# An image normalisation, attention and wide convolution kernel: the value phase in half turns, each with one tile's taps beside the tile before's projection

**Profile.** One profiled execution on the slowest core, in us unless ns is written; L12 is line 12 of the kernel. 1 busy time (PEld: TensorE's weight loads), 2 busy tenths in 40 slices (PEclk: granted clock), 3 DMA queues, 4 the chain that ended last, 5 costly groups with the idle time before them and its releaser, 6 DMA issues. The chain is left out here.

```text
span 6797.8 us, 225471 instructions
## 1 busy us (share of the span) xinstructions
PE 5864.5 (86%) x87058; PEld 4889.2 (72%) x87058; DVE 3961.9 (58%) x7448; ACT 2975.6 (44%) x6260; POOL 1844.8 (27%) x1682
## 2 busy tenths in 40 slices
PE   1898889887998899888998799888988899977777
PEld 0786668766886678766876688667876687767777
DVE  6555566456655665556555665566656664555565
ACT  0443344333443344334433344334433443447777
POOL 7003620164004510362005500451026200641111
PEclk9998999999998999999999899999999999989998
DMA  6884578655974589566865588458945785559998
GB/s 149 209 219 139 160 186 222 162 158 164 224 202 134 159 210 222 142 175 174 223 159 172 157 222 211 138 154 207 228 141 164 187 226 139 145 167 299 303 296 269
DMA packets 1067135, 1293.70 MB, mean 190 GB/s; under 512 B 109616, under 2 KB 875776, under 8 KB 1036032
## 3 DMA queue, kind: packets, MB, share of 16 engines
q1 hardware_dynamic: 1041152, 1187.92, 65.1%
q0 software_dynamic: 25600, 100.67, 5.1%
HBM read 774.16 MB, written 514.22 MB: 190 GB/s over the span
## 5 line engine op out<-in xcount | busy, mean ns | idle before, releaser
L792 PE MATMUL bank<-bands,space 128*128 128x96 f16 x57024 | 2641.4, 210 | 218.8 <-DMA space<-yv_scratch 133.0
L792 PEld LDWEIGHTS bank<-bands,space 128*128 128x128 f16 x57024 | 2571.9, 100 | 279.4 <-issue 183.7
L1094 DVE TENSOR_TENSOR space<-bank,space 128x512 f16<-128x512 f32 (+1 forms) x1280 | 882.3, 689 | 715.8 <-ACT space L639 714.1
L639 ACT ACTIVATE space<-bank 128x512 f16<-128x512 f32 (+1 forms) x1280 | 766.9, 599 | 930.6 <-PE bank L782 593.3
L1108 DVE TENSOR_TENSOR rows_sp<-bank,rows_sp 128x384 f16<-128x384 f32 x1056 | 578.7, 557 | 877.6 <-ACT rows_sp L654 874.7
L654 ACT ACTIVATE rows_sp<-bank 128x384 f16<-128x384 f32 x1056 | 514.1, 491 | 1167.7 <-PE bank L792 1165.5
L782 PE MATMUL bank<-xa_hi,w 128*128 (+2 forms) x2560 | 781.2, 387 | 115.6 <-DVE xb L1087 79.4
L592 POOL MEMSET space<- 128x384 f32 x8 | 3.3, 418 | 3009.3 <-DVE m L1175 3009.3
L583 POOL TENSOR_TENSOR sq<-space 128x384 f32<-128x384 f32 x512 | 497.3, 971 | 1168.4 <-ACT space L673 1120.2
L782 PE MATMUL bank<-xb,w 128*128 (+2 forms) x2560 | 773.7, 384 | 0.6 <-issue 0.6
L1469 ACT ACTIVATE mixed_out<-bank,shift,t_sd 128x128 f32<-128x128 f32 x1536 | 555.2, 476 | 174.4 <-PE bank L1451 103.0
(11 more groups left out here) (149 smaller groups left out, 8092.6 us busy)
## 6 DMA issues: line engine op xcount, KB each, us to landing
space<-y_scratch SPq DMA_DIRECT2D x176, 1560.0 KB, 8.1
y_scratch<-space SPq DMA_DIRECT2D x768, 260.0 KB
space<-yv_scratch SPq DMA_DIRECT2D x176, 780.0 KB, 6.2
stage<-in_x SPq DMA_DIRECT2D x480, 256.0 KB, 3.9
zin<-z_scratch SPq DMA_DIRECT2D x64, 1536.0 KB, 8.0
out<-mixed_out POOLq DMA_DIRECT2D x64, 1536.0 KB, 8.9
z_scratch<-space SPq DMA_DIRECT2D x168, 576.0 KB, 4.9
stage<-in_x SPq DMA_DIRECT2D x736, 128.0 KB, 4.9
```

Of the source, the lines that this page charges most:

```text
L639: nc.scalar.activation(ystage[0:m, t, :, 0, 1:1 + W], rows(bank[0:m, :]), ACT.Copy).then_inc(y_hi, 1)
L792: last = nc.tensor.matmul(bank[:, i * BAND:(i + 1) * BAND], tile[:, g_in + i, y_low, dx:dx + W], bands[:, w_low, g_band + i, dx, :], start ...
L1094: nc.vector.tensor_tensor(ystage[0:m, t, :, 1, 1:1 + W], rows(bank[0:m, :]), ystage[0:m, t, :, 0, 1:1 + W], ALU.subtract).then_inc(y_split, 1)
```

**Starting point.**

| | before |
|---|---|
| time, median of 3 | 6817.98 us (6809.89 to 6823.52) |
| profiled execution | 6799.46 us, span 6797.8 us |
| granted TensorE clock, mean | 0.953 |
| PE busy | 5864.5 us, 86% |
| DVE busy | 3961.9 us, 58% |
| ACT busy | 2975.6 us, 44% |
| POOL busy | 1844.8 us, 27% |
| HBM read and written | 774.16 MB and 514.22 MB |

**Task.**

```python
# x: (8, 192, 128, 128) fp32; 4 heads of 48 channels
x = x + L0(group_norm(x))
x = x + L1(group_norm(x))          # group_norm: 32 groups, no affine part

def L0(x):
    qkv = einsum('bchw,oc->bohw', x, w_qkv)            # pointwise, 192 -> 576
    qkv = depthwise_conv_3x3(qkv, w_dw, padding='SAME')
    q, k, v = split(qkv, 3, axis=1)                    # reshaped to (b, heads, 48, h*w)
    q, k = l2norm(q, axis=-1), l2norm(k, axis=-1)
    attn = softmax(einsum('bhcn,bhdn->bhcd', q, k) * temperature)
    out = einsum('bhcd,bhdn->bhcn', attn, v)
    return einsum('bchw,oc->bohw', out, w_proj)

def L1(x):                                             # depthwise over the height, wrapped
    x_cat = concatenate([x, x[:, :, :, :-1]], axis=-1)
    kernel = weights[:, :, :, arange(128) * 16 // 128]
    return conv(x_cat, kernel, padding='VALID', groups=192) + bias
```

**Modification.** The value phase becomes a pipeline of half turns, one tile each. TensorE interleaves the three banks of taps of a tile with the three output pairs of the tile before it; the third transpose of a tile is moved behind the next tile's first bank of taps, and the first two lie between pointwise units. ScalarE and VectorE follow that order. SyncE issues the load of the second tile (s = 1) for the next turn in the middle of the turn, and each store of z half a turn later. In `z_pair` the waits on `z_split` and `z_summed` stand behind the first of its two copies; the low half of z is, as before, made from the fp32 copy in SBUF. The quads are divided anew: the queries and keys run four quads ahead (five before), the values six; in the query-and-key phase the load of the next turn's second tile is issued after the third slot's stores (after the second's before), and the value phase takes four quads of the next image (five before). In the diff, removed bodies that stand in the kernel above are left out.

```diff
-EARLY = 5
+EARLY_Q, EARLY_V, EARLY_S = 4, 6, 5
...
 def q_slot(it, i, late):
...
+    if late and it * PER + EARLY_Q + i >= LOADS:
+        more = [EARLY_S] if it == ITERS - 1 and i == PER - 1 else []
+        return [(n, t, Q_SET[(n * NV + t) % 3]) for n in early(it, i) + more for t in range(NQ, NB)]
+    return [(it * PER + EARLY_Q + i, t, Q_SET[t]) for t in range(NQ)]
+def v_units(it, s):
+    last = isinstance(it, int) and it == MAIN - 1
+    every = [(it * PER + EARLY_V + i, t, V_SET[(i * NV + t) % 3])
+             for i in range(PER - 1 if last else PER) for t in range(NQ, NB)]
+    return every[s * 3:s * 3 + 3]
+def ahead_units(it, s):
+    made = {(MAIN, 0): (), (MAIN, 1): (0,), (MAIN + 1, 0): (1,), (MAIN + 1, 1): (2, 3)}[it, s]
+    return [(n, t, V_SET[(t + 1) % 3]) for n in made for t in range(NQ)]
+def ahead_quads(it, s):
+    return {(MAIN, 0): (0, 1), (MAIN, 1): (2,), (MAIN + 1, 0): (3,), (MAIN + 1, 1): (4,)}[it, s]
+def before(it, s):
+    return (it, 0) if s else (it - 1, 1)
...
-        return LOADS if isinstance(it, int) and it == MAIN else it * PER + EARLY + 2 * s
+        return LOADS if isinstance(it, int) and it == MAIN else it * PER + 5 + 2 * s
     def q_refill(b, u, i, late, ahead):
         it = turn(u)
...
+        if not late and not (isinstance(it, int) and it == MAIN - 1 and i > 0):
+            after_norm(b, quad(u, EARLY_Q + 1 + i)[0])
+            load(b, quad(u, EARLY_Q + 3 + i), 3)
+        elif not late and ahead:
+            after_norm(b, quad(u, EARLY_Q + 1 + i)[0])
+            load(b + 1, quad((0, 0), i - 1), 2)
         elif late and ahead:
             for n in early(it, i):
                 after_stats(b + 1, n)
                 load(b + 1, quad((0, 0), n + 2), 2)
...
+    def v_refill(b, u, i):
+        after_stats(b + 1, quad(u, EARLY_S + i)[0])
+        if isinstance(turn(u), int) and turn(u) == MAIN - 1 and i > 0:
+            load(b + 1, quad((0, 0), i - 1), 3)
         else:
-            after_stats(b + 1, quad(u, EARLY + i)[0])
-            if isinstance(it, int) and it == MAIN - 1 and i > 0:
-                load(b + 1, quad((0, 0), i - 1), 3)
-            else:
-                load(b + 1, quad(u, EARLY + 2 + i), 2)
+            load(b + 1, quad(u, EARLY_S + 2 + i), 2)
...
         if final:
             load_values(b, 0, 1, 4)
-        else:
-            load_tile(b, it + 1, 1, rows_for(it, 1))
         store_y(b, q_slot(it, 2, late))
         q_refill(b, u, 2, late, ahead)
-
...
+    def v_main(b, u, ahead, first=False):
         it = turn(u)
...
+        load_values(b, it + 1, 0, rows_for(it, 0))
         if ahead:
...
+            v_refill(b, u, 0)
+        if not first:
+            store_z(b, *before(it, 0), PAIRS_T)
+        store_y(b, v_units(it, 0))
+        load_values(b, it + 1, 1, rows_for(it, 1))
         if ahead:
-            v_refill(b, u, 1, late)
-        if work:
-            store_y(owner, v_slot(it, 2, late))
+            v_refill(b, u, 1)
+        store_z(b, *before(it, 1), PAIRS_T)
         if ahead:
-            v_refill(b, u, 2, late)
-        if not final:
-            load_values(b, it + 1, 1, rows_for(it, 1))
-        store_z(b, it, 1, pairs_in(1, final))
+            v_refill(b, u, 2)
+        store_y(b, v_units(it, 1))
+    def v_late(b, it, ahead):
+        for s in range(2):
+            if it < ITERS - 1:
+                load_values(b, it + 1, s, LOADS)
+            store_z(b, *before(it, s), PAIRS_T)
+            if ahead:
+                if it == ITERS - 1 and s:
+                    sp.wait_ge(v_full, 2 * BANKS_V + (b + 1) * TILES * BANKS_V)
+                    settled(sp)
+                    load_tile(b + 1, 0, 0, 2)
+                store_y(b + 1, ahead_units(it, s))
+                for n in ahead_quads(it, s):
+                    after_norm(b + 1, n)
+                    load(b + 1, quad((0, 0), n + 2), 3)
...
         act.wait_ge(acc_full, pair + 1)
         if rp == 0:
             act.wait_ge(z_stored, 16 + (b * TILES + it * 2 + s) * 16)
-        act.wait_ge(z_split, pair + 1)
-        act.wait_ge(z_summed, pair + 1)
         nc.scalar.activation(z_out[:, :, 2 * rp:2 * rp + 2, 0, :].rearrange("p g r c -> p r g c"),
                              z_bank(s, rp)[:, 0:2 * C].rearrange("p (r g c) -> p r g c", r=2, c=CG),
                              ACT.Copy, scale=1.0 / UP ** 2)
+        act.wait_ge(z_split, pair + 1)
+        act.wait_ge(z_summed, pair + 1)
         nc.scalar.activation(zf[:, rp, :], z_bank(s, rp)[:, 0:2 * C], ACT.Copy,
                              scale=1.0 / UP ** 2).then_inc(z_copied, 1)
...
+    def values(b, it, s, first=False):
+        for q in range(BANKS_V):
+            value_high(b, it, s, q)
+            if not first:
+                z_pair(b, *before(it, s), q)
+    def v_main(b, u, first=False):
         it = turn(u)
...
+        for s in range(2):
+            values(b, it, s, first and s == 0)
+            y_high(b, v_units(it, s))
+    def v_late(b, it, ahead):
+        for s in range(2):
+            if ahead and it == MAIN and s == 0:
+                value_high(b, it, s, 0)
+                z_pair(b, *before(it, s), 0)
+                value_high(b, it, s, 1)
+                root(b * 2 + 2, GROUPS + 2)
+                z_pair(b, *before(it, s), 1)
+                value_high(b, it, s, 2)
+                z_pair(b, *before(it, s), 2)
+                for n in ahead_quads(it, s):
+                    normalise_hi(b + 1, quad((0, 0), n))
+                act.wait_ge(borders, 2 * (b + 2))
+                settled(act)
+            else:
+                values(b, it, s)
+                if ahead:
+                    units = ahead_units(it, s)
+                    step(b + 1, units[0:3], b + 1, quad((0, 0), ahead_quads(it, s)[0]))
+                    y_high(b + 1, units[3:4])
+                if it == ITERS - 1 and s:
+                    z_pair(b, it, s, 0)
+                if ahead:
+                    y_high(b + 1, units[4:])
...
+    def v_tile(b, it, s, owner, units, first=False):
+        last_t, last_s = before(it, s)
+        for q in range(BANKS_V):
+            if not (first and q < AHEAD):
+                value_taps(b, it, s, q)
+            if not first:
+                if q == 0:
+                    transpose_pair(b, last_t, last_s, 2)
+                output_pair(b, last_t, last_s, q)
+        for rp in range(2):
+            pointwise(owner, units[rp:rp + 1])
+            transpose_pair(b, it, s, rp)
+        pointwise(owner, units[2:3])
+    def v_late(b, it, ahead):
+        for s in range(2):
+            if ahead and it == MAIN and s == 0:
+                last_t, last_s = before(it, s)
+                value_taps(b, it, s, 0)
+                transpose_pair(b, last_t, last_s, 2)
+                output_pair(b, last_t, last_s, 0)
+                pe.wait_ge(y_split, 3 + (b + 1) * UNITS)
+                settled(pe)
+                stats_sums(b + 2, colbs[1])
+                for q in range(1, BANKS_V):
+                    value_taps(b, it, s, q)
+                    output_pair(b, last_t, last_s, q)
+                for rp in range(2):
+                    transpose_pair(b, it, s, rp)
+                pe.wait_ge(st_read, b + 2)
+                settled(pe)
+            else:
+                units = ahead_units(it, s) if ahead else []
+                v_tile(b, it, s, b + 1, units)
+                if it == ITERS - 1 and s:
+                    transpose_pair(b, it, s, 2)
+                    pointwise(b + 1, units[3:4])
+                    output_pair(b, it, s, 0)
+                    pointwise(b + 1, units[4:])
...
-    def v_main(b, u, ahead):
+    def v_tile(b, it, s, owner, units, quads, norms=(), first=False):
+        last_t, last_s = before(it, s)
+        if not first:
+            copy_transposed(b, last_t, last_s, 2)
+        value_low(b, it, s, 0)
+        if not first:
+            z_low(b, last_t, last_s, 0)
+        for at in quads[0:1]:
+            stats_load(b + 1, at)
+        value_low(b, it, s, 1)
+        if not first:
+            z_low(b, last_t, last_s, 1)
+        for at in quads[1:]:
+            stats_load(b + 1, at)
+        value_low(b, it, s, 2)
+        for at in norms:
+            normalise_scale(owner, at)
+        if not first:
+            z_low(b, last_t, last_s, 2)
+        for rp in range(2):
+            copy_transposed(b, it, s, rp)
+            y_low(owner, units[rp:rp + 1])
+        y_low(owner, units[2:3])
+        for at in norms:
+            normalise_lo(owner, at)
+    def v_main(b, u, ahead, first=False):
         it = turn(u)
...
+        quads = [quad(u, EARLY_S + i) if ahead else None for i in range(PER)]
+        v_tile(b, it, 0, b, v_units(it, 0), quads[0:1] if ahead else (), (), first)
+        v_tile(b, it, 1, b, v_units(it, 1), quads[1:] if ahead else ())
+    def v_late(b, it, ahead):
+        for s in range(2):
+            norms = [quad((0, 0), n) for n in ahead_quads(it, s)] if ahead else []
```

(104 more changed lines are left out.)

93 lines of the change are left out of this document (2 added, 91 removed).

**Outcome.** Change in run time: -3.1%.

| | before | after |
|---|---|---|
| time, median | 6813.93 us (6800.33 to 6823.52) | 6608.29 us (6590.43 to 6610.61) |
| span of the profiled execution | 6797.8 us | 6608.5 us |
| granted TensorE clock, mean | 0.953 | 0.961 |
| PE busy | 5864.5 us | 5767.1 us |
| span less PE busy | 933.3 us | 841.4 us |

The ratio is 0.9694, with a 95% interval of 0.9669 to 0.9718: faster by 3.1%. The matmuls of PE are the same in number (x87058). Of the 189.3 us that the span lost, 91.9 us are idle time of TensorE and 97.4 us are busy time.

A forecast was written before the change was run, and what follows sets the result against it. The prediction took TensorE to bound the kernel, with gaps in the value phase only. Its terms, 100 + 110 + 35 - 30 = 215 us off 6818 us, gave 6603 us; it predicted 6605 us, between 6500 and 6750 in 8 of 10 cases.

The forecast's parts named there:

- The value load: Value phase: the taps' 133.0 us wait for the value load, issued half a turn earlier, loses 110 us.
- The transposes: Value phase: the transposes' 170.4 us wait for VectorE's copy out of their one bank loses 100 us.
- The pointwise units' wait on normalised rows: Last turns: with a quad normalised ahead, this 79.4 us wait loses 35 us.
- The outputs' wait on z's copies: Value phase: counted as a new wait, within the 30 us added back together with the ystage stores.
- The four waits that it called the largest of layer 0: TensorE's waits for transposed copies 170.4, value load 133.0, normalised rows 79.4 and split values 67.6 us, 450.4 us in sum.
- The new waits: 30 us added back for outputs waiting on z's copies and for ystage stores that follow each other more closely.
- The taps' wait for split values: Value phase: 67.6 us, left as it is, since a tile's banks drain while the same engines split the previous tile's outputs.
- stores of the staging buffer that follow each other closely: The stores of ystage, counted as a new wait within the 30 us added back.
- the forecast's way to the other side: Query-and-key phase: second tile's load 4 us late in some 9 turns of 8 images, 288 us back, 6891 us; slower: 0.09.

The follow-up runs named there:

- a kernel on the same chip that is as fast as the changed one: The changed kernel with z_pair's waits on z_split and z_summed put back ahead of its first copy: 6529.79 us beside 6793.84 us, ratio 0.9622.

**Why the prediction was right in its number and wrong in its terms.**

The forecast was 6605 us, between 6500 and 6750, and the kernel took 6608.29 us (ratio 0.9694, 0.9669 to 0.9718). On two other chips the ratio was 0.9604 and 0.9555, 6542.77 and 6506.91 us, which lie in the range too. The sum behind the number, 245 us of waits removed and 30 us added, doesn't hold term by term. That it came within 4 us on the first chip is luck: idle time that was forecast to go and stayed was made up by busy time that the forecast didn't have.

**The main cause is the mixing of one tile's taps with the outputs of the tile before.** With half turns, transposes and loads as in the change, but the three outputs put together behind the three banks of taps, the kernel took 6940.00 us, 2.1% more than before the change (6803.27), where the mixed order took 6613.67 us on the same chip, even with the value load put back to the end of the turn: 326 us between the two. In the kernel before, only the first tile of a turn had its outputs beside taps, two of three. A tile's taps fill banks that ScalarE and VectorE must copy out before the third can start; an output pair of about 1.1 us between two banks of taps covers part of that time. With the outputs elsewhere the taps waited 398.7 us for a drained bank, with them in between 211.8 us, on the same chip. Two things stay open. Part of what the outputs cover is a wait that the change itself brought, ScalarE's for a staging buffer (5.63 us in one such case), so the 326 us are no price of mixing in another kernel. And neither the place of the transposes nor the new division of the quads was tried alone.

**The value load: 110 us forecast, and the mechanism was wrong.** TensorE's waits on it did go, all 133.0 us. But with the load alone moved in the kernel before, the time stayed (6799.75 beside 6803.27 us), and the waits of the transposes grew from 170.4 to 317.1 us: the forecast took a wait's total for what its removal brings. In the changed kernel the early load is worth 98.9 us on one chip (6605.79 against 6506.91 us), near the forecast by another way: TensorE waits for the load in neither; the late load lengthened ScalarE's waits for the staging stores from 721.8 to 791.8 us and the taps' from 146.4 to 220.8 us. In the kernel before it was the early load that lengthened ScalarE's waits for the value stores, from 229.6 to 355.8 us. That a load issued beside those stores holds them up fits both and wasn't isolated.

**The transposes: 100 us forecast.** Their wait for VectorE's copy, which the forecast was about, fell by 111.5 us (170.4 to 58.9). But a new wait of theirs for split values, 60.0 us, took the place of over half of that, and the forecast had none. **The pointwise units' wait on normalised rows: 35 us forecast, 51.6 us measured** (79.4 to 27.8 us). The forecast put all of the 79.4 us into the last turns of the value phase; by the trace about 40 us lie there, 22 us at the start of the kernel and 17 us in the query-and-key phase, and these last went too. **The outputs' wait on z's copies, 40.8 us before,** went to nothing, where the forecast put it among the new ones. The four waits that it called the largest of layer 0 leave out one of 100.0 us at the start of the kernel, which stayed (102.0 us) and changes nothing in the sum.

**The new waits: 30 us forecast, and this was the step that failed most.** The taps' wait for split values grew by 103.8 us (67.6 to 171.4), where it was to stay. The cause was named in the forecast and sized far too low: stores of the staging buffer that follow each other closely. ScalarE waits 746.8 us for the value stores, 229.6 us before, because the third unit of a half turn shares a buffer with the first. With a second place for it the kernel took 6320.36 us, 209 us less than a kernel on the same chip that is as fast as the changed one (6529.79 us); ScalarE's wait fell from 735.4 to 24.2 us and that of the taps from 159.8 to 23.2 us. Further, the clearing of the Gram banks at the start of an image waits 68.0 us for VectorE (20.4 us before, on ScalarE's copy), and the taps of the query-and-key phase 48.1 us, a row that was 4.6 us for the same kernel on another chip.

**Why the number came out all the same.** TensorE's idle time fell by 91.9 us and not by 215. The other 97.4 us are busy time of the same 87058 matmuls (96.4 us of it in layer 0), which the forecast didn't have. The records show two parts; both sizes are estimates. First, busy time while the granted clock was at its lower level (1.2 GHz of 2.4) fell from 392 to 258 us in layer 0, by the trace's own records of the clock. At that level the taps' matmuls start 0.080 us apart, at the higher one 0.043 us, so 134 us less of it give back 134 x (1 - 0.043 / 0.080) = 62 us. The mean clock rose from 0.953 to 0.961, and it was 0.90 in the fourth image's value turns of the unmixed kernel, where a bank of taps behind a 3.54 us wait took 3.06 us instead of 1.69. Second, a matmul of 96 columns has 206 ns in the records, while 36 of them end in 1.70 us, so they stand (1.70 - 0.206) / 35 = 0.043 us apart: each time TensorE runs dry it shows 0.163 us of busy time in which nothing more starts. It ran dry 597 times in layer 0 before and 379 times after, which is 218 x 0.163 = 36 us. Together that is 98 us, beside 97.4 us measured.

The ends of matmuls are modelled in a profile, but ScalarE's copies that waited for taps started 0.036 us after such an end (the median of 1353 such copies in the kernel before), so the 206 ns stand. The Trainium skill, page "TensorE: Matmul & The Clock Gate", section "Single matmul latency", gives (398 + N) / 2.4 ns at full clock, an estimate of 205.8 ns for 96 columns, and the trace agrees. Its section "Back-to-back issue gap" gives N / 2.4 + 2.5 for the gap of a matmul by itself, an estimate of 42.5 ns, and says that a stream with weight loads takes longer, about 81 ns for 128 columns. Here each matmul has its weight load, and they start 43 ns apart at 96 columns and 56 ns at 128 (the transposes): the trace agrees with the formula and not with the figure for a stream, and the measurement decides.

**The query-and-key phase** was the forecast's way to the other side, 288 us if its second tile's load came late. It grew by 86.3 us, but not by that load: no row of waits on it is there beyond the 10.7 us at the start that were there before. About 43 us are the 40 pointwise units that moved there, and 37.2 us are idle time of TensorE, 73.7 us in all. On other chips the phase took 2854.6 and 2861.2 us for the same kernel, with 27.9 and 32.2 us of idle time; ScalarE's wait for the query-and-key stores was 191.2 and 312.8 us there and 448.7 us in the first run, and the stores took 7.1 and 7.9 us to land against 8.7. So part of this loss comes and goes with how fast the stores land.

**What to carry to other kernels.**

A wait's total in the trace is no price of its remedy. Removing 133.0 us of waits on a load brought nothing, as the next thing in TensorE's order wasn't ready either; removing the cause of a row of 159.8 us brought 209 us. So move the one load or copy alone before its waits enter a sum. Where banks must be copied out before they are filled again, put independent work of another tile between the fills, and then follow ScalarE's and VectorE's orders for anything that waits on a DMA: a copy that waits for a store to land holds up every drain behind it. Count what gaps cost beyond their length, too: here about half of the gain, 97.4 of 189.3 us, was busy time.

**What the hardware showed that was not expected.**

- The same changed kernel took 0.9694, 0.9604 and 0.9555 of the kernel before on three chips, with intervals of about 0.002 to each side that don't overlap, while the kernel before moved by no more than 0.3% (6793.84 to 6813.93 us). Of the 101 us between the first and the last, 56 us lie in the query-and-key phase and 34 us in value turns 0 to 8. Each chip had one set of runs, so whether it is the chip or the time of the runs isn't shown. A difference of under 1.5% between two variants needs both on one chip.
- A store of 260.0 KB out of the staging buffer took 8.7 us from issue to landing at the median of the changed kernel's first run, longer than the 1560.0 KB load of a tile out of the same scratch (7.6 us). The Trainium skill, page "DMA: Bandwidth & Descriptors", section "Anatomy of one DMA — SWDGE (gpsimd) path", gives 2.0 us plus bytes over 436 GB/s for a DMA from GpSimd's queue, an estimate of 2.6 us; these came from SyncE's queue and were not alone, and the measured 8.7 us decides.

```profile
space<-y_scratch SPq DMA_DIRECT2D x176, 1560.0 KB, 7.6
y_scratch<-space SPq DMA_DIRECT2D x768, 260.0 KB, 8.7
```
